# Quarter 0's gate projections move beside the first steps, x_proj moves ahead of pair 7's turns, and the last feed-forward goes by tiles

### What does this kernel compute?

```
h = tok(x)                                  # patches, q k v, 12 heads, softmax, wo
h = concatenate([h, txt], axis=1)           # (16, 96, 192)
h = h + mixer(layernorm(h), ...)
h = h + ffn(layernorm(h), ...)

# mixer
xi, z = split(x @ W_in)                     # 384 channels each
u = silu(causal_conv4(xi))                  # along the 96 tokens
delta, B, C = split(u @ W_x)                # 48, 16, 16; delta = softplus(delta @ W_dt + b_dt)
y = selective_scan(u, delta, A, B, C) + u * D     # 16 states a channel
return (y * silu(z)) @ W_out

# ffn: bitlinear = rmsnorm, 8-bit quantization per token, ternary weights
up, gate = split(bitlinear(x, w_in));  return bitlinear(silu(gate) * up, w_out)
```

### What was edited?

Three things are changed. In the front, quarter 0's three z projections leave it and become jobs of steps 0 (PE), 1 (`tanh_z`) and 1 and 2 (`silu_z`). What made u is brought forward: `first_tap(0, 2)` to the head of turn 7 on ACT, `conv(0, 2)` ahead of add_bo(4), `silu_first` ahead of softmax_out(6); `x_proj(0)` now stands ahead of turn_prob(7) on PE, and all three `dt_proj` and `softplus` in turn 8, with both ACT table loads; `sum_later(0, 0)` too. In the tail, `finish` of quarter 2 moves behind the last quarter's input quantization on DVE, gate and up products alternate by tile, DVE's three operations on a tile are interleaved, and of the output's quantization tiles 1 and 2 go to DVE on both sides of the transposition. The last store is that of tiles 0 and 1 in place of tile 2.

```diff
+AT.update({("finish0", NQ - 2): STEPS + 12, ("finish1", NQ - 2): STEPS + 13})
+AT.update({("q2b", NQ - 1): STEPS + 28, ("q2a", NQ - 1): STEPS + 29, ("f2b", NQ - 1): STEPS + 30, ("f2a", NQ - 1): STEPS + 31,
+           ("finish1", NQ - 1): STEPS + 31, ("finish0", NQ - 1): STEPS + 32})
+for i in range(NTL):
+    AT.update({("gate%d" % i, NQ - 1): STEPS + 14 + i, ("up%d" % i, NQ - 1): STEPS + 14 + i})
...
+AT.update({(name, 0): g for name, g in dict(z0=0, z1=0, z2=0, tz0=1, tz1=1, tz2=1, zs0=1, zs1=2, zs2=2).items()})
...
-JOBS = [("turn", 0, 0), ("turn", 0, 1), ("xi", 0, 0), ("xi", 0, 1), ("xi", 0, 2), ("z", 0, 0), ("z", 0, 1), ("z", 0, 2),
-        ("x", 0, 0), ("dt", 0, 0), ("dt", 0, 1), ("dt", 0, 2)]
+JOBS = [("turn", 0, 0), ("turn", 0, 1), ("xi", 0, 0), ("xi", 0, 1), ("xi", 0, 2), ("x", 0, 0), ("dt", 0, 0), ("dt", 0, 1), ("dt", 0, 2)]
...  SP: the last quarter's stores
-                store(q, 0)
-                store(q, 1)
+            store(NQ - 1, 1)
+            store(NQ - 1, 0)
...  PE: the front's turns 7 to 9
                 if i == 7:
                     in_proj("xi", 0, 2)
-                    in_proj("z", 0, 0)
                 if i == 8:
-                    in_proj("z", 0, 2)
+                    x_proj(0)
                 if 0 <= i - 1 < PAIRS:
                     turn_prob(i - 1)
...
-                if i == 7:
-                    in_proj("z", 0, 1)
                 if i == 8:
-                    x_proj(0)
-                if i == 9:
-                    dt_proj(0, 0)
-                    dt_proj(0, 1)
-            dt_proj(0, 2)
+                    for m in range(CT):
+                        dt_proj(0, m)
...  ACT: the front
+                if i == 7:
+                    first_tap(0, 2)
                 if i == 8:
                     tanh_first()
+                    A.activation(warm[:, 0:1], v128[:, 0:1], ACT.Softplus)
+                    x_out(0)
...  DVE: the last quarter's feed-forward
-                        times_up(q, b)
+                        if q < LAST:
+                            times_up(q, b)
+                        elif b == 0:
+                            times_up(q, 0)
+                            times_up(q, 1)
+                            gain_last(q, 0)
+                            times_up(q, 2)
+                            max_out(q, 0)
+                            gain_last(q, 1)
+                            max_out(q, 1)
+                            gain_last(q, 2)
+                            max_out(q, 2)
...
                         scale_out_last(q)
                         quant_out_last(q, 2)
+                        quant_out_last(q, 1)
+                        q2_out_last(q, 2)
+                        q2_out_last(q, 1)
...  DVE: the front
+                if i == 8:
+                    silu_first()
                 if 0 <= i - 2 < PAIRS:
                     softmax_out(i - 2)
+                if i == 7:
+                    conv(0, 2)
                 if 0 <= i - 3 < PAIRS:
                     add_bo(i - 3)
```

More of the change, by code:

```diff
@@ L405, in _ @@
                     store(q - 2, 1)
-            for q in range(NQ - 2, NQ):
-                store(q, 0)
-                store(q, 1)
+            store(NQ - 2, 0)
+            store(NQ - 2, 1)
+            store(NQ - 1, 1)
+            store(NQ - 1, 0)
             sp.wait_ge(sem("out_stored"), 32 * NQ)
@@ L1129, in _ @@
                                  ).then_inc(sem("p_ready"), 1)
-                if i == 9:
-                    A.activation(warm[:, 0:1], v128[:, 0:1], ACT.Softplus)
-                    x_out(0)
                 p = i - 2
@@ L1148, in _ @@
                     first_tap(0, 1)
-                if i == 7:
-                    first_tap(0, 2)
-                    tanh_z(0, 0)
                 if i == 8:
-                    tanh_z(0, 1)
-                    tanh_z(0, 2)
-            for m in range(CT):
-                softplus(0, m)
-            A.activation(warm[:, 1:2], v128[:, 0:1], ACT.Exp)
+                    for m in range(CT):
+                        softplus(0, m)
+                    A.activation(warm[:, 1:2], v128[:, 0:1], ACT.Exp)
             for g in range(FIRST_STEP, 0):
```

52 lines of the change are left out of this document (30 added, 22 removed).

### What does the profiler show before the change?

The page is one execution under the profiler, slowest core; times in us unless marked ns, Lnnn a source line. Parts: engine busy times, 40 slices in busy tenths (PEclk is TensorE's granted clock), DMA queues, the critical chain, the costliest instruction groups (busy, mean ns, idle before and its releaser), DMA issues.

```text
span 513.7 us, 5089 instructions
## 1 busy us (share of the span) xinstructions
PE 390.4 (76%) x1484; PEld 218.3 (42%) x1484; DVE 402.6 (78%) x481; ACT 339.3 (66%) x604; POOL 366.5 (71%) x288
## 2 busy tenths in 40 slices
PE   4999898783798958996976798886647776665753
PEld 1336575551354524562542355543323442332422
DVE  2341565227999999999899998999999999889644
ACT  1125543247867887776888868896986776897253
POOL 3005650007888899979998999989889999979501
PEclk9999999686798978998696799987997797887977
DMA  8980000019100035500002460000047000000000
GB/s 313 172 157 1 1 1 2 0 35 385 76 1 1 6 122 167 201 0 4 0 1 91 184 217 0 12 17 0 9 181 274 29 16 9 1 1 0 0 24 24
DMA packets 11612, 35.11 MB, mean 68 GB/s; under 512 B 2384, under 2 KB 6272, under 8 KB 11360
## 3 DMA queue, kind: packets, MB, share of 16 engines
q1 hardware_dynamic: 11184, 33.99, 20.9%
q10 hardware_dynamic: 400, 0.79, 0.4%
HBM read 33.40 MB, written 1.38 MB: 68 GB/s over the span
## 4 chain that ended last, share of the span: by engine, by line
POOL 23%; DVE 19%; PE 15%; issue 11%; ACT 4%; DVEq 0%; POOLq 0%; ACTq 0%
POOL big L470 10%; DVE PS L1316 10%; POOL big L476 8%; PE PS L822 6%; PE PS L598 5%; DVE big L1331 2%; PE PS L748 2%; DVE big L1325 1%; ACT PS L1006 1%; DVE PS L1322 1%; DVE big L1410 1%; POOL big L514 1%; DVE big L1414 1%; ACT big L1045 1%; PE PS L802 1%
## 5 line engine op out<-in xcount | busy, mean ns | idle before, releaser
L822 PE MATMUL PS<-big,eighth 128*128 128x384 f32 x384 | 170.3, 583 | 67.2 <-POOL big L476 66.8
L1316 DVE TENSOR_TENSOR_SCAN PS<-PS,big 128x768 f32<-128x768 f32 x96 | 168.5, 1755 | 9.0 <-ACT PS L1006 6.7
L470 POOL TENSOR_TENSOR big<-big,bc 128x768 f32<-128x768 f32 x96 | 174.5, 1829 | 0.8 <-DMA bc<-bc_rows 0.8
L822 PEld LDWEIGHTS PS<-big,eighth 128*128 128x128 f32 x384 | 82.5, 225 | 140.0 <-POOL big L476 86.8
L1006 ACT ACTIVATE PS<-big,Aneg 128x384 f32<-128x384 f32 x192 | 103.7, 572 | 36.8 <-DVE big L1331 23.4
L476 POOL TENSOR_TENSOR big<-big,bc 128x768 f32<-128x768 f32 x60 | 108.7, 1812 | 25.2 <-DVE big L1325 25.0
L1015 ACT ACTIVATE big<-big,guard,Ahalf 128x380 f32<-128x380 f32 x192 | 122.3, 690 | 0.0
L1325 DVE SCALAR_TENSOR_TENSOR big<-big,PS 128x768 f32<-128x768 f32 x60 | 57.0, 950 | 5.8 <-ACT big L1015 0.5
L435 POOL TENSOR_TENSOR big<-bc,cst_sb 96x1536 f32<-96x1536 f32 x8 | 22.0, 2753 | 42.6 <-ACT bc L916 32.3
L598 PE MATMUL PS<-big,w_in_sb 96*128 96x384 f32 x96 | 37.6, 528 | 5.0 <-DVE big L1277 5.0
L598 PE MATMUL PS<-big 128*64 128x34 f32 (+3 forms) x400 | 41.2, 280 | 0.0
(11 more groups left out here) (158 smaller groups left out, 465.1 us busy)
## 6 DMA issues: line engine op xcount, KB each, us to landing
bc<-bc_rows SPq DMA_DIRECT2D x32, 768.0 KB, 4.4
bc<-in_x_cols_dram SPq DMA_DIRECT2D x3, 512.0 KB, 6.6
bc<-in_x_cols_dram SPq DMA_DIRECT2D x1, 1536.0 KB, 8.6
big<-in_f_in_dram SPq DMA_DIRECT2D x1, 768.0 KB, 10.8
out_dram<-h SPq DMA_DIRECT2D x4, 192.0 KB, 2.0
bc<-in_cw_dram ACTq DMA_DIRECT2D x1, 576.0 KB, 5.7
h<-in_bo_dram SPq DMA_DIRECT2D x3, 192.0 KB, 15.9
w_in_sb<-in_w_in_dram SPq DMA_DIRECT2D x1, 576.0 KB, 15.8
```

The lines of the kernel that those rows point to most:

```text
L470: P.tensor_tensor(pair(vR[:, g % VRING]), part(du, q, m).unsqueeze(1).broadcast_to([128, PAIR, QT]), rows_of(g, 0), ALU.mult).then_inc(sem ...
L822: ins = pe.matmul(y_sum, eighth[:, :], vR[:, g % VRING, QT * e:QT * (e + 1)], start=False, stop=True, skip_group_check=True)
L1316: V.tensor_tensor_scan(h_, h_, vR[:, g % VRING], 0.0, ALU.mult, ALU.add).then_inc(sem("scan_done"), 1)
```

### What were the times without the change?

| | |
|---|---|
| runs | 516.97 us median of 3 (515.38 to 520.09) |
| profiled execution | 515.47 us, span 513.7 us |
| mean granted TensorE clock | 0.877 |
| busy share | PE 76%, DVE 78%, ACT 66%, POOL 71% |
| chain that ended last | POOL 23%, DVE 19%, PE 15%, issue 11%, ACT 4% |

### What happened to the run time?

New time over old: 0.973, so faster.

The changed kernel takes **503.01 us** (median of 4 runs, 502.32 to 504.23), the kernel before on the same chip 516.17 (514.48 to 520.09). The ratio on record, which is not the quotient of these two medians, is 0.973, with a 95% interval of 0.968 to 0.978. Forecast were 503.0, range 498.5 to 508. The profiled execution took 502.32 us, span 500.5, against 515.47 and 513.7: 13.15 us less, where the sum had 13.0.

A forecast was written before the change was run, and what follows sets the result against it. No single engine bounds the whole: hand-over chains in front and tail, DVE in the steps. From the profiled 515.47 us, -12.9 + 1.7 - 1.8 = -13.0 gave 502.5, put at 503.0 for a median; range 498.5 to 508.

The forecast's parts named there:

- rival 5: Front: the moved pieces were hidden anyway and something unseen ends it; half the front's gain, 509 us; chance 0.04.
- The front, -12.9: Front: u complete at 92.95, x_proj at 93.05, so the first scan moves from 120.13 to 107.2, 12.9 us earlier.
- The choice of 3.84 for x_proj: Front: x_proj takes 3.84 us, as before at 1.2 GHz; the other bound was half of that, 1.9.
- rival 1: Front and tail: PE's clock stays up, x_proj -1.9 us, gate and up stretch -1.9; 499 us; chance 0.18.
- The first steps, +1.7: First steps: z work moved there costs 1.7 us, mainly three `silu_z` on DVE; bounds 0 and 3.1.
- From there on everything is the old order, only earlier: Steps after the z work: order unchanged, no further loss, scans 11 us earlier to the last.
- The tail, -1.8: Tail: `finish` moved -1.9, gate and up alternating -0.3, output quantization 0, last store +0.4; 1.8 us less.
- Gate and up alternating: Tail: first gate product to last max takes 8.9 us against 9.3, a gain of 0.3 us.
- Output quantization: Tail: sharing the output's quantization between ACT and DVE priced at 0, between -1.1 and +1.1 us.
- 4 (x_proj a plug): Front: u comes no earlier and x_proj in PE's in-order queue holds up pair 7; 520 us, slower; chance 0.03.
- 2: Front: pair 7's PE work behind x_proj runs at the lower clock, +4.5 us; 507 us; chance 0.10.
- 3: First steps: PE, ACT and DVE wait in a ring, losing a whole step, 3.8 us; about 505 us; chance 0.07.

The follow-up runs named there:

- e4: Kernel before with only quarter 0's z pieces moved from the front to the steps; other front order and tail as before: 504.88 us, ratio 0.980.
- e6: Changed kernel plus three products nobody reads on PE ahead of x_proj's wait for u: 499.84 us, ratio 0.970.
- e1: The changed kernel run again, unedited: 502.98 us, ratio 0.976.
- e5: Changed kernel with quarter 0's z pieces put back at the front's end, behind project(7), instead of beside the steps: 507.27 us, ratio 0.982.
- e10: Changed kernel plus unread PE products: two ahead of x_proj, four ahead of the last quarter's turn_q1, eight ahead of turn_q2(3, 2): 494.88 us, ratio 0.965.
- e13: Changed kernel plus unread PE products: two ahead of x_proj, four and eight in the tail, seven ahead of xi(2, 0): 498.35 us, ratio 0.963.
- e3: Changed kernel with the last quarter's feed-forward back in stage-by-stage order, the moved `finish` kept: 503.03 us, ratio 0.975.
- e8: Changed kernel plus unread PE products in the tail: four ahead of the last quarter's turn_q1, eight ahead of turn_q2(3, 2): 499.39 us, ratio 0.967.
- e9: Changed kernel without the feed-forward by tiles, plus unread PE products: three ahead of x_proj, four and eight in the tail: 501.08 us, ratio 0.969.

### Why was the prediction right, step by step?

**The time** came out to the hundredth, with terms that missed by up to 1.7 us in both directions: so close an agreement is luck, the mechanism is not. One sum of the chances does not hold as told: 0.58, 0.18, 0.10 and 0.07 make the 0.93 by themselves, so the part of rival 5 is not in it.

**The front, -12.9: right, the size 0.6 too small.** u complete 92.29 (forecast 92.95), x_proj 92.35 and 3.73 us (93.05 and 3.84), from x_proj's end to the first scan 9.9 us (10.3). Of the 14.16 us, 13.5 are the change's. What the prediction did not see is which edit brings it: it derived u's time from DVE being free at 88.53 and `first_tap` coming at once. e4 shows that taking z off PE's queue alone gives 12.4 us at the first scan, 0.8 of them there before any edit acts (83.67 against 84.48 at the xi product).

**The choice of 3.84 for x_proj held** (clock 0.52 and 0.62 in its windows), and rival 1's alternative is real: 2.10 us where PE is kept busy (e6). By the Trainium skill (TensorE: Matmul & The Clock Gate, Part 1) the array drops to its lower clock after an idle stretch and regains the higher one after sustained work. The prediction left open whether the short pause would do: in the kernel after the clock was 1.00 up to 92 and fell behind 1.82 us without work, and in e1 it had fallen before that pause, within the values' products (2.35 us instead of 1.35), behind waits of 1.26 and 0.80 us. By the Trainium skill (ScalarE: Activation LUTs, What ACT_TABLE_LOAD costs) a switch of tables takes about 2.66 us, a drain included, and the copy of pair 7 would have waited for that. The measurement decides otherwise: the load took 1.28 us and ended at 102.65, ACT worked again at 102.66, and the copy ran at 103.22 behind PE's turn_out; no drain shows.

**The first steps, +1.7: 1.15.** From scan 0 to scan 3 the gain falls by 1.32 us, of which 0.17 is another thing (`sum_later` took 2.45 us against 2.28). e1 agrees: there the gain rises by 0.21 while `sum_later` took 0.93, 1.35 less than in the kernel before; 1.35 - 0.21 = 1.14. And e5, which has no `silu_z` in the steps, gains 0.66 up to scan 3, just what its `sum_later` was shorter (1.62): without these pieces nothing is lost.

**"From there on everything is the old order, only earlier" is the step that failed.** In the profiled execution after, the gain falls in two more places, both where the next quarter's first input product stands (xi of quarter 1 and of quarter 2, group 0). The first is scan 9, 0.50 us, at xi(1, 0):

```profile
123.76 2.68 PE L606 MATMUL PS<-big,w_in_sb 96*128 96x384 f32 x4
```

In the kernel before the same product took 1.52 us. In nine of the other thirteen executions of the table it took 2.68 to 2.77 us, and the gain fell there by 0.50 to 0.86; in the remaining four (e4, e6, e10, e13) it took 1.55 to 1.92, and the gain rose by 0.14. e5, without `silu_z` in the steps, is among the nine, so the z work is not the reason.

The second costs more: at scan 24 the gain is 13.14 us and at scan 26 11.46. The place is xi(2, 0), in the timeline of the kernel after:

```profile
188.26 2.77 PE L606 MATMUL PS<-big,w_in_sb 96*128 96x384 f32 x4
```

and of the same kernel's second profiled execution, e1:

```profile
187.64 1.46 PE L606 MATMUL PS<-big,w_in_sb 96*128 96x384 f32 x4
```

The same instructions behind the same wait of 1.98 us, one at a granted clock of 0.50 (188 to 190) and one at 1.00 (187 to 189). Of the fourteen executions in the table, seven took 8.55 or 8.56 us from scan 24 to scan 26, with xi(2, 0) in 1.46 us; six took 10.24 or 10.25, with 2.75 to 2.77 us; the fourteenth is e13. e1 lost nothing there; it lost 0.86 us at scan 9 and 1.20 at scan 48, where xi(3, 0) took 2.77 us at clock 0.50 (280 to 282) instead of 2.04, and its last scan stands 0.1 us from that of the kernel after. So 2 us or so are lost in the steps by where the clock falls, a term that the forecast put at nothing; that the fall follows from small shifts of when PE is idle fits the rows, but what decides it in a given execution stays open. The forecast's 11 us "to the last" scan held (11.42) because the front was 0.6 better, 0.6 stood there before any edit, and a later `sum_later` happened to be shorter (0.94 us instead of 1.71, 0.78 at scan 8).

**The tail, -1.8: the sum right (-1.74; -2.4 in e1), its terms not.** `finish`: -1.9 forecast, -2.2 measured to the first gate product, because turn_q1 too ran in 0.86 us instead of 1.52, at the higher clock. Gate and up alternating: -0.3 forecast, -0.04 measured; but the gate and up products themselves took 0.47 us more than before, and against e3, where they took as long, it is -0.36, as forecast. Output quantization: 0 within 1.1; from the last max to the end 9.66 us against 9.12, but 9.02 in e1, so the +0.5 is not the order's: the transpositions took 2.82 us in all three, and the output products behind them 2.45 us at clock 0.50 in the kernel after, 1.48 before (1.00 from 510 on) and 1.83 in e1 (1.00 from 496 on). The last store: +0.4 forecast; from the last DVE work to the end of the span 2.41 us before and 2.42 after, so a store of 192 KB ends no later here.

**The rivals.** 4 (x_proj a plug) was excluded by u at 92.29, and 5 (the pieces hidden anyway) by the first scan at 105.97. 2 did not come in the kernel after: behind x_proj the clock was back at 1.00 from 96 to 110. In e13 it did, for 2.4 us. 3 did not come. 1 did not come by itself; forced by fillers it is worth 1.5 us at the first scan (e6, e10) and 1.8 from the first gate product to the last max (7.45 us in e8 against 9.26), near the 1.9 and 1.9 that it had been given; the last transpositions and what follows them, 1.3 to 1.9 us more, had been left out.

### What carries over to other kernels?

Ask first what an in-order queue makes others wait for: three z products, not needed before the quarter's steps were done, held the chain to the first scan by 11.5 us (e4), and the finer reordering around them brought 2 more there. A piece needed late was cheap beside a stage where DVE is busy nearly all the time (1.15 us) and dear in a hand-over chain (5.2 us). Where a long serial tail runs on PE at half clock, products that nobody reads, started while the clock is still up and over before the real inputs arrive, were worth 3.1 to 3.7 us; ahead of a wait where the clock may already have fallen they were a gamble: 1.5 us gained at the first scan in e6 and e10, nothing in e9, and 1.0 lost by x_proj's end in e13. And one recorded execution does not price a place that hangs on where the clock falls: the kernel after and e1 are one program, and differ by 0.6 us in the tail and by 1.7 between scans 24 and 26.
